# Expert tiles of choice 0: high halves turned by DMA, low halves turned in f16 on TensorE

### What does this kernel compute?

```python
x = x + jnp.tanh(g_xattn[0]) * _L0_xattn_ref(_layernorm(x, axis=-1), ctx_1024, ...)
x = x + jnp.tanh(g_ffn[0]) * _L0_ffn_ref(_layernorm(x, axis=-1), ...)
...
# in _L0_ffn_ref
weights, selected = jax.lax.top_k(gate_probs, TOP_K)          # TOP_K = 2
...
expert_out = jnp.einsum('td,edh->teh', x, expert_w) + expert_b[None, :, :]   # 8 experts, 512 x 512
out = jnp.einsum('te,teh->th', combine_w, expert_out)
```

### What was edited?

It concerns choice 0 only, but for the last point.

- ScalarE makes two arrays from the gathered rows: `y_high` in f16 and `y` in f32. VectorE subtracts them to `y_low`, f16, before any transpose.
- SP turns `y_high` straight into `yT[:, s, 0]` by `dma_start_transpose`, two tiles ahead. TensorE turns `y_low` in f16, one tile ahead, and ScalarE copies it from PSUM to `yT[:, s, 1]`.
- SP loads the table entries of the pass after next in the first three steps of a pass; those of choice 1, but for its first pass, after all steps of choice 0.
- In the steps of the first pass of choice 0 the engines read the number of passes and the expert numbers of choice 1 (`ask_ahead`), which they read before at the start of choice 1.

```diff
+        y_high = spare_room[:, R * 2 * D:R * 3 * D].rearrange("p (s d) -> p s d", s=R)
+        y_low = sb("y_low", [P, R, D], F16)
+        low_banks = [bank[:, 0:D // 2].bitcast(F16).rearrange("p (t q) -> p t q", t=DT) for bank in banks[0:TURNS]]
...
+        def count(engine, c):
+            return engine.value_load(inner_passes[0:1, c.k:c.k + 1], min_val=0, max_val=PASSES - 2) + 1
+        def ask(engine, c):
+            last = count(engine, c)
+            return [last, experts(engine, c, 0), experts(engine, c, last)]
+        def ask_ahead(engine, asked, s, uses_experts=False):
+            if s == 0:
+                engine.wait_ge(listing.listed, 2)
+                engine.nop(nofuse=True)
+                asked.append(count(engine, choices[1]))
+            if s == 1 and uses_experts:
+                asked.append(experts(engine, choices[1], 0))
+            if s == 2 and uses_experts:
+                asked.append(experts(engine, choices[1], asked[0]))
...
+            def turn_high(c, r, s, j):
+                sp.wait_ge(c.y_hi_ready, j + 1)
+                sp.nop(nofuse=True)
+                if later(j, R):
+                    sp.wait_ge(c.expert_summed, j - R + 1)
+                    sp.nop(nofuse=True)
+                sp.dma_start_transpose(out=yT[:, s, 0], in_=y_high[:, s]).then_inc(high_in[s], 16)
...
-            for r in range(1, PASSES):
-                sp.wait_ge(entry_in[0], 16 * (FIRST + R * (r - 1)))
-                fetch(0, r, places(0, r), R * entry_in[0:1])
...
+            def step(r, s, live, _):
+                nonlocal two_ahead
+                if live(2):
+                    _, place, j = at(r, s, 2)
+                    turn_high(choices[0], r, place, j)
+                if isinstance(r, int) and s >= 0:
+                    if r + 2 < PASSES:
+                        if s == 0:
+                            sp.wait_ge(entry_in[0], 16 * (FIRST + R * (r + 1)))
+                            two_ahead = places(0, r + 2)
+                        for n in ((0,), (1, 2), (3, 4), (), ())[s]:
+                            sp.dma_start(slots[:, 0, (r + 2) * R + n, :],
+                                         spots[:, bass.ds(two_ahead[n], 1), :].rearrange("p a w -> p (a w)")).then_inc(
+                                             entry_in[0], 16)
+                    elif s == 0:
+                        sp.wait_ge(entry_in[0], 16 * (FIRST + R * (r + 1)))
...
+            run(sp, choices[0], step, 2, [count(sp, choices[0])])
+            for r in range(1, PASSES):
+                sp.wait_ge(entry_in[1], 16 * (R - FIRST + R * r))
+                fetch(1, r, places(1, r), R * entry_in[1:2])
...
+            def transpose_low(c, j, s):
+                pe.wait_ge(low_ready, j + 1)
+                if later(j, 2):
+                    pe.wait_ge(c.y_lo_ready, j - 1)
+                for t in range(DT):
+                    last = pe.transpose(low_banks[buffer(s)][:, t, :], y_low[:, s, t * P:(t + 1) * P], ident16[:])
+                last.then_inc(c.yT_summed, 1)
-            def multiply(c, j, s, e, first_tiles):
-                pe.wait_ge(c.y_hi_ready, j + 1)
+            def multiply(c, r, j, s, e, first_tiles):
+                if c.k == 0:
+                    pe.wait_ge(high_in[s], 16 * r + 16)
+                else:
+                    pe.wait_ge(c.y_hi_ready, j + 1)
...
+            def split_high(c, r, s, j):
+                act.wait_ge(c.got[s], 16 * r + 16)
+                if later(j, R):
+                    act.wait_ge(high_in[s], 16 * r)
+                    act.nop(nofuse=True)
+                    act.wait_ge(low_ready, j - R + 1)
+                act.nop(nofuse=True)
+                own = slots[:, c.k, bass.ds(j, 1), 2:4].rearrange("p a b -> p (a b)")
+                act.activation(y_high[:, s], c.x_got[:, s, :], ACT.Identity, bias=own[:, 0:1],
+                               scale=own[:, 1:2]).then_inc(c.y_hi_ready, 1)
+                act.activation(y[:, s, :], c.x_got[:, s, :], ACT.Identity, bias=own[:, 0:1],
+                               scale=own[:, 1:2]).then_inc(c.y_ready, 1)
+            def keep_low(c, j, s):
+                if later(j, R):
+                    act.wait_ge(c.expert_summed, j - R + 1)
+                act.wait_ge(c.yT_summed, j + 1)
+                act.copy(yT[:, s, 1], low_banks[buffer(s)]).then_inc(c.y_lo_ready, 1)
...
+            def split_low(c, j, s):
+                dve.wait_ge(c.y_ready, j + 1)
+                if later(j, R):
+                    dve.wait_ge(c.yT_summed, j - R + 1)
+                dve.tensor_tensor(y_low[:, s], y[:, s, :], y_high[:, s], ALU.subtract).then_inc(low_ready, 1)
...
                 def step(r, s, live, pass_experts):
-                    if live(1):
+                    if c.k == 1 and live(1):
                         low_y(c, R * r + s + 1, (s + 1) % R)
...
                     if live(0):
                         weigh_bias(c, r, s, R * r + s, pass_experts[s])
+                    if c.k == 0 and live(2):
+                        _, place, j = at(r, s, 2)
+                        split_low(c, j, place)
```

More of the change, by code:

```diff
@@ L1686, in __init__, with run_experts @@
         self.put = [sem(f"put{s}") for s in range(RING)]
-def run_experts(nc, ident, ones16, w_parts, slots, expert_bias, bias_in, got_rings, comb, x_final, table, listing, banks, spare_room):
+def run_experts(nc, ident, ident16, ones16, w_parts, slots, expert_bias, bias_in, got_rings, comb, x_final, table, listing, banks, spare_room):
     R = RING
@@ L1710, in run_experts @@
         yT = spare_room[:, 0:R * 2 * D].rearrange("p (s l t q) -> p s l t q", s=R, l=2, t=DT)
+        y_high = spare_room[:, R * 2 * D:R * 3 * D].rearrange("p (s d) -> p s d", s=R)
+        y_low = sb("y_low", [P, R, D], F16)
         yT_banks = [bank.rearrange("p (t q) -> p t q", t=DT) for bank in banks[0:TURNS]]
+        low_banks = [bank[:, 0:D // 2].bitcast(F16).rearrange("p (t q) -> p t q", t=DT) for bank in banks[0:TURNS]]
+        low_ready = stack.enter_context(nc.semaphore("low_ready"))
+        high_in = [stack.enter_context(nc.semaphore(f"high_in{s}")) for s in range(R)]
         out_banks = banks[TURNS:TURNS + R]
@@ L1723, in run_experts @@
         spare_bank = out_banks[R - 1]
-        warmed = stack.enter_context(nc.semaphore("warmed"))
         WARM = 14
@@ L1756, in experts, with run @@
                                                             skip_runtime_bounds_check_because="list_tiles clamps it")[1]
[L1759 to L1766, removed]
+        def count(engine, c):
[12 more added lines that the diff above has]
+                asked.append(experts(engine, choices[1], asked[0]))
+        def run(engine, c, step, lead, asked, uses_experts=False):
+            last = asked[0]
+            pass_experts, last_experts = asked[1:] if uses_experts else (None, None)
             for s in range(-lead, R):
@@ L1805, in _ @@
             fetch(0, 0, first, FIRST * entry_in[0:1] + (R - FIRST) * entry_in[1:2])
-            for r in range(1, PASSES):
-                sp.wait_ge(entry_in[0], 16 * (FIRST + R * (r - 1)))
-                fetch(0, r, places(0, r), R * entry_in[0:1])
-                if r == 1:
+            sp.wait_ge(entry_in[0], 16 * FIRST)
+            fetch(0, 1, places(0, 1), R * entry_in[0:1])
+            two_ahead = None
+            def step(r, s, live, _):
[14 more added lines that the diff above has]
+                        sp.wait_ge(entry_in[0], 16 * (FIRST + R * (r + 1)))
+                if first_pass(r) and s == 1:
                     sp.wait_ge(listing.listed, 2)
                     sp.wait_ge(listing.scattered[2], 16 * 2 * GROUP)
[L1812 to L1816, removed]
+                    sp.wait_ge(entry_in[1], 16 * (R - FIRST))
+                    fetch(1, 0, places(1, 0), R * entry_in[1:2])
+            run(sp, choices[0], step, 2, [count(sp, choices[0])])
+            for r in range(1, PASSES):
+                sp.wait_ge(entry_in[1], 16 * (R - FIRST + R * r))
+                fetch(1, r, places(1, r), R * entry_in[1:2])
             sp.wait_ge(entry_in[1], 16 * (R - FIRST + R * PASSES))
@@ L1854, in _ @@
                 listing.scatter(pool, table, 0, t, 1, 2)
+            asked = [[count(pool, choices[0])], []]
             for c in choices:
@@ L1867, in step @@
                         gather(choices[1].got[s - 1], two_ring[:, s - 1, 0], halves, early_x[:, s - 1, :])
-                tiles = run(pool, c, step, LEAD)
+                    if c.k == 0 and first_pass(r):
+                        ask_ahead(pool, asked[1], s)
+                tiles = run(pool, c, step, LEAD, asked[c.k])
                 for s in range(R):
@@ L1877, in _ @@
             for n in range(WARM):
-                again = pe.matmul(spare_bank[:], w_of[:, 0, n % DT, 0:P], w_of[:, 1, n % DT, 0:D], start=True, stop=True)
-            again.then_inc(warmed, 1)
```

(36 more changed lines are left out.)

### Where does the old version spend its time?

How to read it: one execution, slowest core, us unless ns; L and a number is a source line. 1 busy time by engine, 2 the same in 40 slices (tenths; PEclk the granted TensorE clock), 3 DMA queues, 4 the chain that set the end, 5 groups by cost and what they waited for, 6 DMA issues and landing times. The chain is left out here.

```text
span 1354.1 us, 30279 instructions
## 1 busy us (share of the span) xinstructions
PE 1300.3 (96%) x7339; PEld 674.3 (50%) x7340; DVE 1098.9 (81%) x2797; ACT 750.0 (55%) x2724; POOL 705.0 (52%) x645
## 2 busy tenths in 40 slices
PE   7999999999999999999999999996599998999997
PEld 5434455555555555555555555553255553555554
DVE  5777888998998998998999999987477764667775
ACT  4766666656656656656666666663344442444442
POOL 1501223446446445455455455445577776777765
PEclk9999999999999999999999999998699998999999
DMA  8145788888978777978778977887255544687773
GB/s 301 65 160 151 184 197 184 194 182 206 235 189 191 179 180 206 242 181 194 180 181 205 246 184 190 178 165 203 58 163 164 166 141 164 236 257 246 251 246 120
DMA packets 413300, 256.18 MB, mean 189 GB/s; under 512 B 338980, under 2 KB 350308, under 8 KB 413078
## 3 DMA queue, kind: packets, MB, share of 16 engines
q1 hardware_dynamic: 385365, 180.89, 55.3%
q0 software_dynamic: 27840, 74.18, 16.8%
HBM read 111.61 MB, written 75.01 MB: 138 GB/s over the span
## 5 line engine op out<-in xcount | busy, mean ns | idle before, releaser
L1042 ACT ACTIVATE expd<-banks,less 128x77 f32<-128x77 f32 x1024 | 317.4, 329 | 175.9 <-DVE less L1149 174.8
L926 PE MATMUL banks<-arena,zT 128*128 (+1 forms) x2292 | 410.8, 337 | 0.9 <-PEq L162 0.9
L941 PE MATMUL banks<-u_sb,pT 128*128 128x512 f16 x1728 | 383.5, 379 | 1.9 <-DMA pT<-p_parts 1.2
L1899 PE MATMUL banks<-arena 128*128 x1440 | 335.4, 384 | 1.6 <-DVE arena L1977 1.6
L926 PEld LDWEIGHTS banks<-arena,zT 128*128 128x128 f16 x2292 | 219.0, 98 | 165.3 <-issue 1.4
L941 PEld LDWEIGHTS banks<-u_sb,pT 128*128 128x128 f16 x1728 | 168.8, 98 | 199.5 <-DVE x_out L1174 2.2
L1899 PEld LDWEIGHTS banks<-arena 128*128 128x128 f16 x1440 | 142.2, 99 | 149.0 <-issue 8.3
L1042 ACT ACTIVATION_READ_ACCUMULATOR expd<-banks,less 128x1 f32 x1024 | 214.4, 209 | 0.0
L1619 POOL DMA_INDIRECT table<-payload,row_i x128 | 159.7, 1248 | 60.1 <-issue 34.9
L1926 ACT CAST arena<-banks 128x512 f16<-128x512 f32 x120 | 70.2, 585 | 205.6 <-PE banks L1886 205.6
L1977 DVE TENSOR_TENSOR arena<-banks,arena 128x512 f16<-128x512 f32 x120 | 82.9, 691 | 117.0 <-ACT arena L1926 113.9
(11 more groups left out here) (185 smaller groups left out, 1656.6 us busy)
## 6 DMA issues: line engine op xcount, KB each, us to landing
comb<-x_out SPq DMA_DIRECT2D x64, 512.0 KB, 3.2
x_ln<-in_x_dram SPq DMA_DIRECT2D x64, 256.0 KB
x_res<-in_x_dram SPq DMA_DIRECT2D x64, 256.0 KB, 2.8
w_raw<-in_L_ffn_expert_w_dram SPq DMA_DIRECT2D x64, 128.0 KB, 2.3
u_dram<-u_stage SPq DMA_DIRECT2D x12, 512.0 KB, 2.8
u_sb<-u_dram SPq DMA_DIRECT2D x6, 1024.0 KB, 7.4
arena<-in_L_xattn_w_kv_dram SPq DMA_DIRECT2D x4, 1024.0 KB, 7.8
slots<-table SPq DMA_DIRECT2D x150, 2.0 KB
```

The lines of the kernel that those rows point to most:

```text
L926: last = pe.matmul(scores[s][k][:, 0:n], zT[:, s, zp, t, :], m, start=(t == 0 and (zp, mp) == PRODUCTS[0]), stop=(t == DT - 1 and (zp, mp) ...
L941: last = pe.matmul(mix[:], pT[:, s, pp, k, :], u_sb[:, k, up, :], start=(k == 0 and (pp, up) == PRODUCTS[0]), stop=False)
L1042: last = act.activation(expd[:, s, h * KEYS:(h + 1) * KEYS], scores[s][k][:, at:at + KEYS], ACT.Exp, bias=less[:, s, h:h + 1], scale=1.0 / ...
L1899: last = pe.matmul(c.out_bank[s][:], yT[:, s, yp, t, :], w_of[:, bass.ds(e, 1), t, wp * D:(wp + 1) * D].rearrange("p a n -> p (a n)"), sta ...
```

### What were the times without the change?

| what | us |
|---|---|
| median of 3 runs | 1357.23 (1352.8 to 1357.97) |
| the profiled execution, its own time | 1356.19 |
| span of its profile | 1354.1 |
| PE busy in the span | 1300.3 (96%) |
| DVE busy | 1098.9 (81%) |
| ACT busy | 750.0 (55%) |
| POOL busy | 705.0 (52%) |
| expert matmuls (L1899), 1440 of them, busy | 335.4 |
| f32 transposes of the expert tiles (L1886), 480 of them, busy | 73.4 |

### What did the forecast say?

TensorE was taken to bound choice 0, with GpSimd close behind. 1357.2 - 8 (tiles) + 1.5 (start) - 1 (early asking) = 1349.7 us, 8 times in 10 between 1343 and 1360 us.

### What happened to the run time?

New time over old: 1.0031, so close to no change.

The kernel after takes 1359.59 us (median of 32 runs, 1354.46 to 1366.2) against 1356.06 us for the kernel before in the same rounds: ratio 1.0031, 95% interval 1.002 to 1.0042. It is slower by a third of a per cent, where 1349.7 us had been forecast. The profiled execution of the kernel after took 1361.29 us, 1.7 us above its median, so the profiles differ by more than the medians.

What follows compares the result with a forecast made beforehand.

Steps and rivals of the forecast that it cites:

- TensorE's floor falls to 2.81 us a tile: Choice 0 of the expert stage: f16 low-half transposes save TensorE 0.21 us a tile, at most 10.5 us over 50 tiles.
- GpSimd allows 2.90 us, perhaps less since its scatter may get shorter, so 0.16 us a tile remain: Choice 0: GpSimd's gather, scatter and gaps limit the gain to 0.12 us a tile; 0.16 us, 8 us in all, was counted.
- The high halves land 3.4 us after issue, two tiles ahead, so they are hidden: Sync queue in choice 0: transposes land after about 1.2 tiles, issued two ahead, so no steady cost was expected.
- The comparison with choice 1: DMA load: busy for 0.54 of choice 0 before, against 0.76 in choice 1, where TensorE still keeps working.
- The start costs 1.5 us, because the first transpose can't hide: Start of choice 0: the first tile can't hide its high-half transpose, so 1.5 us was added.
- Early asking saves 1 us: Change of choices: asking early for counts and expert numbers saves perhaps 1 us; the wait is mostly for choice 0's data.
- The way to slower that was named: Choice 0: transposes and gathers slow each other, 3.2 us a tile, 9 us more, 1367 us with the start; slower had chance 0.13.

### Why was the prediction wrong?

The main cause of the measured outcome: the faster pace of TensorE is real and would save 0.21 x 43 = 9 us over the 43 steady tiles of choice 0, but 6 to 10 us of it go back in late steps of the same stretch (tiles that take longer than 2.815 us), and the start of choice 0 gets some 1.7 us longer. That alone makes the change worth nothing. The loss comes from a jump: at the last pass of choice 0 each engine branches over the code of passes that these inputs don't need. TensorE's branch, nearly hidden before, now stops it for 2.2 to 4.3 us and leaves it at half clock behind the stop. With the code that is jumped over taken out of both kernels, the old one takes 0.9989 (0.9979 to 0.9999) and the new one 0.9988 (0.9973 to 1.0003) of the original time. By the ratios the jump costs the changed kernel (1.0031 - 0.9988) x 1356 = 5.8 us and the original one 1.5 us; the 4.3 us between them are as much as the whole 0.31% by which the change is slower. The profiles agree: without the jump the new kernel gains 3.2 us in the 43 tiles and 0.9 us in the last four, and loses 2.2 us at the start and 1.2 us at the change of choices.

Three steps of the prediction failed: the rest that GpSimd leaves of the gain was mis-sized, the high halves and gathers were judged hidden by the median landing, and no term stood for the jump. In the prediction's order:

- *TensorE's floor falls to 2.81 us a tile.* Right: undisturbed tiles took 2.815 us, against 3.03 us. Working out the f16 transposes by the rate of the f16 matmuls was good to 0.01 us.
- *GpSimd allows 2.90 us, perhaps less since its scatter may get shorter, so 0.16 us a tile remain.* The floor was right, the hope was not, and the term was mis-sized. The scatter did fall, from 1.25 us to a mean of 1.11 to 1.16 us with whole transposes, but the gather rose from 1.02 to 1.12 to 1.17 us. With the gaps GpSimd needed 2.86 to 2.93 us a tile, which leaves 0.10 to 0.17 us of the 0.21 us. With the transposes cut to a quarter and the jump gone the pace was GpSimd's, 2.93 against 2.92 us.
- *The high halves land 3.4 us after issue, two tiles ahead, so they are hidden.* Half right. At the median they landed after 3.7 us and were hidden; at the tail they were not, up to 6.8 us. The step that failed was to judge the load on DMA by the median: the share rose from 0.55 to 0.85, a packet of GpSimd's gathers and scatters took 0.168 us instead of 0.141, gathers landed after 4.1 us instead of 3.5 and up to 5.5, and any late one holds up the chain gather, split, subtraction, transposes. Turning only a quarter of each high half took the share to 0.59 and the late steps to 3.0 and 4.9 us in two profiles, against 5.9 to 10.1 us in four with whole transposes. Above GpSimd's own sum, an estimate from its durations and gaps, the 43 tiles took 1.2 to 7.5 us with whole transposes, and -0.5 and 0.4 us with a quarter. So the 43 tiles gained -1.0 to 3.2 us, where 43 x 0.16 = 6.9 us had been counted. The comparison with choice 1, where TensorE keeps working at a DMA share of 0.76, misled; its tile takes 3.03 us, which would leave a late transfer more time, but that this is the reason was not tried. The Trainium skill, page "DMA: Bandwidth & Descriptors", section "SWDGE vs HWDGE vs iDMA", says that inside each DMA engine the queues fed by GpSimd and by the sync engine are served in turn. The slower packets of GpSimd's queue next to the transposes agree with it.
- *The start costs 1.5 us, because the first transpose can't hide.* Right on average: from TensorE's warming matmuls to tile 2 it was 19.24 us (mean of four profiles) against 17.54 us. In three of the four TensorE waited 2.3 to 3.2 us for the first high half, and the start took 19.4 to 20.6 us; in the fourth it didn't wait for it, and the start took 16.85 us. The sum named the wait but not the clock: in the three it stood at half for 10.2 us at the start, instead of 6.8 us. Single executions of the start cost between -0.7 and 3.0 us, so that their mean falls near 1.5 us is partly luck.
- *Early asking saves 1 us.* Not shown: with the reads put back the kernel took 1.0027 of the original time, against 1.0031 with them early.
- *Missing from the sum: the jump.* TensorE's branch took 3.47 us before, of which 0.70 us showed. In the changed kernels with the jump it took 4.4 to 6.4 us and began later against its matmuls, and TensorE stood still for 2.2 to 4.3 us, in one execution for a further 3.1 us. Behind the stop the granted clock was 0.50, and twelve matmuls took 4.2 to 4.4 us instead of 2.75 us; before, it stayed at 1.00 there. The Trainium skill, page "TensorE: Matmul & The Clock Gate", section "What's actually happening", gives 1.2 and 2.4 GHz as the two levels; the rows agree, since the matmuls start 0.43 us apart there instead of 0.216 us.

The way to slower that was named, transposes and gathers holding each other up, was the right one, and it came in part: 2.95 to 3.05 us a tile, not the 3.2 us of that sentence. It alone would have ended near no change.

What stays open: why TensorE's branch takes longer in the changed kernel. Load from the transposes is at most a part, since with a quarter of them the branch took 4.69 us, and 4.41 us and 6.35 us in two executions of the very same kernel; but 8 KB packets of the instruction queue near it took up to 1.5 us even then, against 0.44 us at most before. Two things are new besides: the sync engine now branches too, and ScalarE branches within 0.2 us of TensorE, where it came 0.66 us later before, so that more instruction fetches may fall together. Neither was tried by itself. That GpSimd's gathers take longer in the changed kernels is measured, but its cause isn't known either.

### What carries over to other kernels?

When the busiest engine is relieved, work out the floor of the next one from its durations plus its smallest gaps, and add slack for transfers by their slowest landing, not their median: here the second engine took 2 to 5 us of the 9 us, and slow landings 1 to 7 us more. Look for places where every engine jumps in the program, since a jump that hides behind queued work costs nothing until the queue runs out sooner. To tell whether a change is good in itself, take such a jump out of both versions and compare those.

### What did the runs show of the hardware?

- A branch of TensorE over the code of five passes took 3.5 us before and 4.4 to 6.4 us in four executions of changed kernels. 8 KB packets of the instruction queue near it took 0.31 to 0.44 us each before; in the changed kernels most took longer, up to 3.2 us with whole transposes and up to 1.5 us with a quarter of them. Leaving that code out was worth 5.8 us in one kernel and 1.5 us in the other.
- A DMA transpose of 128x512 f16 from SBUF to SBUF took 0.71 us of all 16 engines, an estimate from its packets' times next to gathers and scatters: 131072 bytes / 0.71 us = 185 GB/s. The Trainium skill, page "DMA: Bandwidth & Descriptors", section "Latency and other measured facts", gives 261 GB/s for transposes with a non-contiguous middle dimension; the figure here is lower.
- With the transposes beside them, packets of GpSimd's queue took 0.168 us instead of 0.141 us.
- GpSimd's issue of a gather took 0.99 to 1.03 us before, and in the changed kernel anything from 1.00 to 1.50 us for the same instruction.
- The granted clock of TensorE was 0.50 behind each stop of TensorE at the last pass of the changed kernels (2.2 to 4.3 us of standing still), and stayed at 1.00 where it had stood still for 0.70 us.
